# A two-layer perceiver kernel on eight cores: where the branch body that runs stands in each engine's program

## Chip, cores and metric

The kernel runs on all 8 cores of one Trainium2 chip. The metric is the device time in microseconds (us) of one execution, taken on the slowest of the eight cores. Each core handles 2 of the 16 sequences, 128 token rows in all, and no core talks to another.

## What is computed

The reference adds six blocks to a stream of 16 x 64 tokens of width 512, each on the layer norm of the stream. The first one concerns this change:

```python
x = x + _L0_xattn_ref(_layernorm(x), ctx_1024, mask_BxS2_ik0, ...)   # attention over 1601 context rows, beside a gated feed-forward
x = x + _L0_attn_ref(_layernorm(x), ...)     # causal attention, 16 heads
x = x + _L0_ffn_ref(_layernorm(x), ...)      # token mix with the previous token, squared relu
x = x + _L1_xattn_ref(_layernorm(x), ...)    # attention over three looked-up context rows
x = x + _L1_attn_ref(_layernorm(x), ...)     # attention inside blocks of 64
x = x + _L1_ffn_ref(_layernorm(x), ...)      # ternary weights, gelu
...
sim = jnp.where((mask == 0)[:, None, None, :], -jnp.inf, sim)   # in _L0_xattn_ref: only rows with mask 1 are attended to
mask_BxS2_ik0 = jnp.where(_validS2, 0, 1)                        # in the inputs: 1 only from row _lenS2 on, at least 1201
```

The mask admits only rows at the end of the 1601, so with the inputs given all but the last 400 rows are masked out. The kernel does not take that for granted: it looks at the mask on the chip and has code for both cases.

## The kernel before

**Stages.** Every core streams 42 weight blocks of 1 MB each through a ring of seven places in SBUF (three more places are added later). SyncE issues these loads in the order of a list `UNITS`, and waits before each one until the former tenant of its place has been read. ("q" 0 and 1, "ffg" 0, "ffa" 0, "ffg" 1, ... come first; the last 400 context rows of each of the two sequences and their transposes are loaded between them.) Most products are done in two bf16 parts: GpSimd computes the low part of a weight block (L1603), which is why it waits for weight loads, and VectorE the low part of an activation. "Lowering" below means such an instruction of GpSimd.

**The branch.** VectorE tests whether any of the first rows has a mask of 1 and writes a flag (L1191). TensorE, ScalarE and VectorE each load that flag into a register (`value_load`, L675, L968, L1319) and then pass two conditional bodies, one behind the other:

```python
with pe.If(head_used > 0):
    path("full", steps_full())
with pe.If(head_used < 1):
    path("short", steps_short())
```

`path(name, steps)` writes one engine's instructions of a list of steps. `steps_full` handles four pieces of the context per sequence, `steps_short` only the last. With the inputs given the flag is 0, so the first body is jumped over and the second one runs. SyncE and GpSimd have no branch.

**The short path**, in the order of TensorE: ("ffg", 0) is 16 fp32 products written as 32 matmuls (L499); ("kv", 0) is the key-value product of sequence 0 from its transposed context `cT` (L565); then ("ffa", 0), ("kv", 1), the transposes of the keys ("kt", L576), the rest of the gated feed-forward mixed with the score maxima ("max", L587), exponentials and value products (L605 to L617). VectorE scales the kv results (L1236), forms the hidden state (L1294) and its low parts (`hlow`, L1301), sums the weight magnitudes (`gsum`, L1147), gets the threshold over TensorE (`gamma`, L511), ternarises four weight blocks (L1159 and L1164), normalises the attention output (`oT`, L1278 and L1284). The last product of the path, ("xo", 0 and 1), is L655 on TensorE, 16 matmuls. ScalarE applies silu to the ffg results (L955) and exponentiates.

**The tail** is everything behind the two bodies: VectorE takes statistics of the accumulated sum (L1102) and normalises (L1114), TensorE turns the result (L464), and five more layers follow. The first long VectorE operation there is the addition of a bias row to the stream, L1350.

Of the kernel before, what the change touches and what calls it, by code (L numbers as in the profile page):

```python
# [51 lines left out]
def rows_of(c):  # L52
    return WIDE if c == 0 else CHUNK // 4
# [66 lines left out]
def steps_short():  # L120

    start = [("ffg", 0), ("kv", 0, TAIL, 0, 0), ("ffa", 0), ("kv", 1, TAIL, 1, 1), ("kt", 0, TAIL, 0, 0), ("ffg", 1),
             ("kt", 1, TAIL, 1, 1), ("ffa", 1)]
    scores = [("max", b, TAIL, b, j, 0, 1) for b in range(NB) for j in range(8)]
    scores.insert(10, ("shift", 0, 1))
    values = []
    tiles = [(b, kt, half) for b in range(NB) for kt in range(4) for half in range(2)]
    for n in range(len(tiles) + 2):
        if n < len(tiles):
            b, kt, half = tiles[n]  # L130
            values.append(("exp", b, TAIL, b, kt, half, n))
        if n >= 2:
            b, kt, half = tiles[n - 2]
            values.append(("pv", b, TAIL, b, kt, half, n - 2, kt == 0, kt == 3))

    wide = [("ffg", 2), ("ffa", 2), ("ffg", 3), ("ffa", 3)]
    scores = weave(scores, wide, 3)
    narrow = [("ff2", i) for i in range(4)]
    low_hidden = [("hlow", i) for i in range(1, 4)]
    gsum, gamma, thr, *tern = [[step] for step in TERNARY_STEPS]  # L140
    return (start + scores + [("table",)] + SUMS[:1] + values[:2] + SUMS[1:2] + narrow[:1] + SUMS[2:3] + [("shift", 1, 1)] + values[2:4]
            + low_hidden + SUMS[3:] + values[4:6] + gsum + values[6:8] + gamma + thr + tern[0] + [("window",)] + values[8:10] + tern[1] + values[10:12]
            + narrow[1:2] + tern[2] + values[12:] + tern[3] + narrow[2:] + [("rows",), ("xo", 0), ("xo", 1)])


def steps_full():

    order = [(n, i) for i in range(4) for n in ("ffg", "ffa")] + [("hlow", i) for i in range(1, 4)] + [("ff2", 0)] + SUMS\
        + TERNARY_STEPS + [("ff2", i) for i in range(1, 4)]
    n, g = 0, 0  # L150
    for b in range(NB):
        for c in range(CHUNKS):
            order += [("kv", b, c, c, n), ("kt", b, c, c, n)]
            order += [("max", b, c, c, j, c, CHUNKS) for j in range(8)]
            n += 1
        order.append(("shift", b, CHUNKS))
        tiles = [(c, kt, half) for c in range(CHUNKS) for kt in range(4) for half in range(2)]
        for i in range(len(tiles) + 2):
            if i < len(tiles):
                c, kt, half = tiles[i]  # L160
                order.append(("exp", b, c, c, kt, half, g + i))
            if i >= 2:
                c, kt, half = tiles[i - 2]
                order.append(("pv", b, c, c, kt, half, g + i - 2, i - 2 < 2, i - 2 >= len(tiles) - 2))
        g += len(tiles)
    return order + [("rows",), ("window",), ("xo", 0), ("xo", 1)]


def weave(many, few, lead):

    out = list(many[:lead])
    rest = many[lead:]
    at = 0
    for i, item in enumerate(few):
        out.append(item)
        until = (i + 1) * len(rest) // len(few)
        out += rest[at:until]
        at = until
    return out + rest[at:]
# [72 lines left out]
def build(nc, a, out):  # L252
    ctx = ExitStack()
    with ctx:
# [205 lines left out]
        def _(pe):  # L460
# [212 lines left out]

            pe.wait_ge(flag_ready, 1)
            head_used = pe.value_load(flag[0:1, 0:1], min_val=0, max_val=1)  # L675
            with pe.If(head_used > 0):
                path("full", steps_full())
            with pe.If(head_used < 1):
                path("short", steps_short())


            def take(key, high=True):
# [185 lines left out]
        def _(act):  # L868
# [8 lines left out]
            def load_context(n, natural, b, c):  # L877

                R, s0 = rows_of(c), start_of(c)
                for kt in range(loads_of(c)):  # L880
                    w = R if c == 0 else CHUNK
                    act.dma_start(cT[n % 2][:, :, kt * R:kt * R + w], a["ctx_t"][b][:, :, s0 + 100 * kt:s0 + 100 * kt + w])\
                        .then_inc(ctx_in[n % 2], 16)
                    act.dma_start(cN[natural][0:R, kt:kt + (1 if c == 0 else 4), :],
                                  a["ctx"][b * SCTX + s0 + 100 * kt:b * SCTX + s0 + 100 * kt + w]
                                  .rearrange("(t r) d -> r t d", r=R)).then_inc(nat_in[natural], 16)
# [16 lines left out]
            def path(name, steps):  # L903
                bk = paths[name]

                def kv(b, c, slot_, n):
                    if name == "full":
                        if c == 0:

                            act.wait_ge(mrow_in, 16 * (b + 1))  # L910
                            if b:
                                bk.wait_freed(act, ("kt", b - 1, CHUNKS - 1))
                            act.dma_start(mrow[96:97], a["mask_rows"][b:b + 1]).then_inc(mrow_in, 16)

                        if n < 2:
                            act.wait_ge(ctx_in[n], 16)
                            act.wait_ge(nat_in[n], 16)
                        else:
                            bk.wait_ready(act, ("kv",) + divmod(n - 2, CHUNKS))
                        act.wait_ge(stats_done, NB + n)  # L920
                        load_context(n, 0, b, c)

                def kt_(b, c, slot_, n):
                    key = "kt", b, c
                    R = rows_of(c)
                    bk.wait_ready(act, key)
                    src = psum[0:XD, bk.at[key][0], 0:4 * R]
                    copy(KA[0:64, slot_, 0:4 * R], src)
                    copy(KA[64:128, slot_, 0:4 * R], src).then_inc(bk.high(key), 1)

                def exponent(b, c, slot_, kt, half, n):
                    key = "exp", n
                    R = rows_of(c)
                    if n == 0:
                        act.wait_ge(bias_ready, 1)
                    if n >= 4:
                        act.wait_ge(pv_done, n - 3)
                    bk.wait_ready(act, key)
                    t = 16 * b + 4 * c + kt
                    act.activation(PT[0:R, n % 4, :], psum[0:R, bk.at[key][0], :], ACT.Exp, bias=key_bias[0:R, t:t + 1])\  # L940
                        .then_inc(bk.freed(key), 1)

                def pv(b, c, slot_, kt, half, n, first_, last_):

                    if last_:
                        act.wait_ge(pv_done, n + 1)
                        bank = psum[:, bk.at["ot", b, half][0]]
                        copy(sums[64 * half:64 * half + 64, b], bank[64 * (1 - half):64 * (1 - half) + 64]).then_inc(sums_copied, 1)

                def gate(i):  # L950
                    key = "ffg", i
                    if i >= 2:
                        bk.wait_freed(act, ("ffa", i - 2))
                    bk.wait_ready(act, key)
                    act.activation(silu[:, i % 2], psum[:, 5], ACT.Silu).then_inc(bk.freed(key), 1)  # L955

                def load_rows():

                    act.dma_start(rows[:], a["rows"].rearrange("(o r) d -> o r d", o=1).to_broadcast([P, 4, D])).then_inc(rows_loaded, 16)

                do = {"kv": kv, "kt": kt_, "exp": exponent, "pv": pv, "ffg": gate, "abs": abs_sum, "rows": load_rows,
                      "table": lambda: act.activation(warm[0:1], ident[0:1, 0:1], ACT.Exp)}
                for step in steps:
                    if step[0] in do:
                        do[step[0]](*step[1:])

            act.wait_ge(flag_ready, 1)
            head_used = act.value_load(flag[0:1, 0:1], min_val=0, max_val=1)  # L968
            with act.If(head_used > 0):
                path("full", steps_full())  # L970
            with act.If(head_used < 1):
                path("short", steps_short())

# [106 lines left out]
        def _(dve):  # L1082
# [234 lines left out]

            dve.wait_ge(flag_ready, 1)
            head_used = dve.value_load(flag[0:1, 0:1], min_val=0, max_val=1)  # L1319
            with dve.If(head_used > 0):  # L1320
                path("full", steps_full())
            with dve.If(head_used < 1):
                path("short", steps_short())


            c = Chain(dve, dve_step)
# [405 lines left out]
```

## Time and profile before

| what | us |
|---|---|
| runs of the kernel, median (lowest to highest of 3) | 292.6 (292.2 to 294.57) |
| span of the profiled execution on its slowest core, core 4 | 288.2 |
| spans of the eight cores in that execution | 278.5 to 288.2 |
| busy on core 4: TensorE matmuls, VectorE, GpSimd, ScalarE | 228.6, 195.9, 116.2, 72.7 |

The span runs from the first to the last instruction of one core. The median of the timed runs lies 4.4 us above the profiled span; that is launch and end, which the span leaves out. PE is TensorE's matmuls, PEld its weight loads, DVE is VectorE, ACT is ScalarE, POOL is GpSimd and SP is SyncE. A name with a q (SPq, ACTq, DVEq, PEldq) is that engine's sequencer, which waits, branches and issues DMAs. In a row of the timeline come the start, the duration, the engine, the line, the operation with its tiles and shapes and the count, and in brackets how long the engine was idle before it and what ended that. "issue" in that place means that the profile shows nothing that the engine waited for.

### The profile page before, as it was taken

What the parts mean: (1) busy time and instruction counts of PE and PEld (TensorE: products, weight loads), DVE (VectorE), ACT (ScalarE), POOL (GpSimd) and SP (SyncE); (2) the same over time, 40 slices, a digit from 0 to 9 for tenths busy, and PEclk for the clock granted to TensorE, in tenths of its full rate; (3) what the DMA queues carried; (4) which work ended last, traced back from release to release, by engine and by line L of the source; (5) the groups of instructions that cost most, each with busy time, mean ns of one, the idle gap of its engine ahead of it and who ended that gap; (6) DMA issues with size and microseconds to landing.
All of it is one profiled execution on the core that took longest, in us unless ns stands there. A gap on an engine that the chain in (4) does not pass through costs nothing.

```text
span 288.2 us, 4734 instructions; the slowest of 8 cores (278.5 to 288.2 us)
## 1 busy us (share of the span) xinstructions
PE 228.6 (79%) x1955; PEld 163.5 (57%) x1955; DVE 195.9 (68%) x322; ACT 72.7 (25%) x117; POOL 116.2 (40%) x76
## 2 busy tenths in 40 slices
PE   7391799999789971969197879828983997999895
PEld 5391799996334431448065666528562956655552
DVE  1624525856789999469968365994998867655294
ACT  2111102109715500013011754201002112232450
POOL 8800014971492774079704224640891090000000
PEclk9688699999979995799958989995996999999999
DMA  3999999999862480399996121811970000000000
GB/s 101 318 266 222 347 317 327 346 339 332 343 250 98 150 313 24 123 366 339 248 327 239 27 121 58 306 80 35 365 330 0 2 0 2 2 2 0 1 2 36
DMA packets 9924, 51.20 MB, mean 178 GB/s; under 512 B 1606, under 2 KB 2632, under 8 KB 4392
## 3 DMA queue, kind: packets, MB, share of 16 engines
q1 hardware_dynamic: 9224, 48.46, 49.5%
q10 hardware_dynamic: 432, 1.57, 1.7%
q0 software_dynamic: 240, 0.79, 1.4%
q8 instruction: 18, 0.29, 0.4%
q14 instruction: 10, 0.08, 0.1%
HBM read 50.55 MB, written 0.26 MB: 176 GB/s over the span
## 4 chain that ended last, share of the span: by engine, by line
PE 48%; DVE 39%; issue 8%; DMA 2%; ACT 2%; DVEq 0%; SPq 0%
PE psum L480 10%; PE psum L499 9%; DVE ternary L1159 6%; PE psum L655 4%; DVE X L1350 4%; PE psum L491 4%; DVE small L1095 3%; PE psum L464 3%; PE psum L836 2%; PE psum L565 2%; PE psum L862 2%; DVE scratch L1278 2%; PE psum L517 2%; DMA win<-in_gamma 2%; DVE scratch L1391 2%
## 5 line engine op out<-in xcount | busy, mean ns | idle before, releaser
L1603 POOL TENSOR_TENSOR low<-ring 128x2048 bf16<-128x2048 f32 x20 | 76.8, 3848 | 105.8 <-DMA ring<-in_weights 65.9
L517 PE MATMUL psum<-ident 128*128 128x256 bf16 x295 | 39.2, 296 | 1.6 <-POOLq L1569 1.6
L517 PEld LDWEIGHTS psum<-ident 128*128 128x128 bf16 x295 | 31.0, 106 | 9.8 <-issue 1.8
L499 PE MATMUL psum<-yTf,ring 128*128 128x128 f32 x192 | 25.7, 299 | 8.4 <-issue 7.6
L499 PEld LDWEIGHTS psum<-yTf,ring 128*128 128x128 f32 x192 | 25.1, 214 | 9.0 <-issue 8.9
L480 PE MATMUL psum<-yT,ring 128*128 128x128 bf16 x320 | 21.5, 227 | 2.3 <-ACT yT L870 2.3
L870 ACT ACTIVATE scratch<-psum 128x512 bf16<-128x512 f32 (+4 forms) x23 | 12.2, 540 | 43.7 <-PE psum L464 12.8
L480 PEld LDWEIGHTS psum<-yT,ring 128*128 128x128 bf16 x320 | 19.9, 102 | 3.6 <-issue 3.1
L1603 POOL TENSOR_TENSOR scratch<-ring 128x2048 bf16<-128x2048 f32 x4 | 16.8, 4192 | 9.6 <-DMA ring<-in_weights 9.6
L617 PE MATMUL psum<-scratch 100*128 100x512 f32 x32 | 17.3, 635 | 0.0
L655 PE MATMUL psum<-scratch,oT 128*128 128x512 f32 x16 | 9.5, 761 | 7.5 <-DVE oT L1284 7.5
L1164 DVE SCALAR_TENSOR_TENSOR ternary<-ring,small,ternary 128x2048 bf16<-128x2048 f32 x5 | 15.0, 2994 | 0.1
L940 ACT ACTIVATE scratch<-psum,key_bias 100x512 f32<-100x512 f32 x16 | 10.9, 687 | 13.5 <-PE psum L607 13.5
L464 PE MATMUL psum<-ident,ybuf 128*128 128x128 f32 x20 | 4.1, 343 | 12.7 <-DVE ybuf L1114 9.1
L491 PE MATMUL psum<-ring,scratch 128*128 128x512 bf16 x48 | 11.8, 386 | 1.7 <-ACT scratch L870 1.7
L1350 DVE TENSOR_TENSOR X<-X,rows 128x512 f32<-128x512 f32 x2 | 12.6, 6304 | 0.0
L1159 DVE TENSOR_SCALAR ternary<-ring,small 128x2048 bf16<-128x2048 f32 x5 | 11.9, 2384 | 0.3 <-DVE oT L1284 0.2
L655 PEld LDWEIGHTS psum<-scratch,oT 128*128 128x128 f32 x16 | 3.9, 251 | 12.8 <-issue 12.8
L1102 DVE BATCH_NORM_STATS2 small<-psum 128x6 f32<-128x512 f32 x4 | 2.8, 698 | 12.1 <-PE psum L491 7.3
L1333 DVE TENSOR_TENSOR scratch<-psum,scratch 128x512 bf16<-128x512 f32 x7 | 4.8, 691 | 8.7 <-ACT scratch L870 8.6
L464 PE MATMUL psum<-ident,scratch 128*128 128x128 f32 x24 | 4.7, 331 | 7.6 <-DVE scratch L1474 5.8
L464 PEld LDWEIGHTS psum<-ident,ybuf 128*128 128x128 f32 x20 | 2.7, 171 | 13.9 <-DVE ybuf L1114 10.0
(220 smaller groups left out, 430.9 us busy)
## 6 DMA issues: line engine op xcount, KB each, us to landing
ring<-in_weights SPq DMA_DIRECT2D x36, 1024.0 KB, 11.2
scratch<-in_weights SPq DMA_DIRECT2D x6, 1024.0 KB, 14.9
scratch<-in_ctx SPq DMA_DIRECT2D x2, 800.0 KB
scratch<-in_ctx_t SPq DMA_DIRECT2D x2, 800.0 KB, 21.9
rows<-in_rows ACTq DMA_DIRECT2D x1, 1024.0 KB, 5.3
scratch<-in_mu ACTq DMA_DIRECT2D x2, 256.0 KB, 13.7
X<-in_x SPq DMA_DIRECT2D x1, 256.0 KB, 3.3
win<-in_gamma SPq DMA_DIRECT2D x1, 256.0 KB, 6.2
```

Source lines behind the costliest of these rows:

```text
L464: ins = pe.transpose(bank[:, k * P:(k + 1) * P], src[:, k * P:(k + 1) * P], ident[:])
L480: ins = pe.matmul(bank[:, sl], w[:, k, sl], x[:, k, :], start=at + m + k == 0 and part != 1, stop=at == 2 and m == KC - 1 and k == KC - 1 ...
L491: ins = pe.matmul(bank, x[:, k, :], w[:, k, :], start=first and n == 0 and k == 0, stop=last and n == 2 and k == KC - 1)
L499: ins = pe.matmul(bank[:, m * P:(m + 1) * P], whole(key)[:, k, m * P:(m + 1) * P], yTf[:, k, :], start=k == 0, stop=k == KC - 1)
L517: pe.matmul(bank[:, 0:2 * P], still[:, 0:P], still, start=True, stop=True)
L617: ins = pe.matmul(psum[:, 3 + 2 * b + half, :], kvs[0:R, slot_, kt, XD * (1 - half):XD * (3 - half)], PT[0:R, n % 4, :], start=first_, sto ...
L655: ins = pe.matmul(psum[:, 7], xT[:, k, :], whole(key)[:, k, :], start=False, stop=key == ("xo", 1) and k == KC - 1)
L870: return act.activation(dst, src, ACT.Copy)
L1159: c.link(dve.tensor_scalar(ternary[:, 4 * w + i], whole((("fc", "proj")[w], i)), nthr[:, w:w + 1], None, ALU.is_lt))
L1164: dve.scalar_tensor_tensor(out=t, in0=whole((("fc", "proj")[w], i)), scalar=thr[:, w:w + 1], in1=t, op0=ALU.is_gt, op1=ALU.subtract)\
L1350: dve.tensor_tensor(X[:], X[:], rows[:, 2 * n], ALU.add).then_inc(x_biased, 1)
L1603: pool.tensor_tensor(low_of(unit), whole(unit), high_of(unit), ALU.subtract).then_inc(pool_low, 1)
```

## The change

On each of the three engines there is now one conditional branch in place of two. The body that runs when the flag is 0 (short) stands right behind it; the other body (full) stands behind that. The short body ends in an unconditional jump over the full body to the tail, and its first instruction is a prefetch hint that names this jump. The steps themselves, their order and every wait inside the bodies are the same.

```diff
             pe.wait_ge(flag_ready, 1)
             head_used = pe.value_load(flag[0:1, 0:1], min_val=0, max_val=1)
-            with pe.If(head_used > 0):
+            pe.br_cond(head_used > 0, "pe_full", "pe_short")
+            with nc.body("pe_short", valid_engines=[mybir.EngineType.PE]):
+                ahead = pe.mark_branch_hint_location()
+                path("short", steps_short())
+                pe.br("pe_tail").branch_hint(ahead)
+            with nc.body("pe_full", valid_engines=[mybir.EngineType.PE]):
                 path("full", steps_full())
-            with pe.If(head_used < 1):
-                path("short", steps_short())
+                pe.br("pe_tail")
+            nc.switch_bb("pe_tail")
```

The same edit stands in the programs of ScalarE (`act`) and VectorE (`dve`).

TensorE before, at the place between its two bodies. The first two rows are the end of the full body, the last four the start of the short one:

```order
L617 MATMUL psum<-scratch 128x512 x3
L655 MATMUL psum<-scratch,oT 128x512 x8
L676 UNCONDITIONAL_BRANCH
L678 COMPARE_AND_BRANCH
L499 MATMUL psum<-yTf,ring 128x128 x16
L565 MATMUL psum<-win,scratch 100x128 x16
L499 MATMUL psum<-yTf,ring 128x128 x16
L565 MATMUL psum<-win,scratch 100x128 x16
```

These rows stand some 240 rows of matmuls behind the first conditional branch, which jumps to the second.

TensorE now, at the same flag:

```order
L675 TENSOR_LOAD flag
L675 ISA x2
L676 COMPARE_AND_BRANCH
L678 BRANCH_PREFETCH_HINT
L499 MATMUL psum<-yTf,ring 128x128 x16
L565 MATMUL psum<-win,scratch 100x128 x16
L499 MATMUL psum<-yTf,ring 128x128 x16
L565 MATMUL psum<-win,scratch 100x128 x16
```

The short body follows its branch with the hint between them, and the rows of the full body have moved behind the short one's jump.

VectorE before, at the end of the short body (the last ternarisation) and the start of the tail (the statistics of the sum):

```order
L1284 TENSOR_TENSOR oT<-psum,scratch 64x4x64 x4
L1159 TENSOR_SCALAR ternary<-ring,small 128x2048
L1164 SCALAR_TENSOR_TENSOR ternary<-ring,small,ternary 128x2048
L1322 UNCONDITIONAL_BRANCH
L1102 BN_STATS small<-psum 128x6
```

VectorE now, at the end of the short body (line numbers of this engine are 10 higher by the edits above it):

```order
L1294 TENSOR_TENSOR oT<-psum,scratch 64x4x64 x4
L1169 TENSOR_SCALAR ternary<-ring,small 128x2048
L1174 SCALAR_TENSOR_TENSOR ternary<-ring,small,ternary 128x2048
L1334 UNCONDITIONAL_BRANCH
L1304 TENSOR_TENSOR hid<-psum,scratch 128x512 x4
```

What follows the short body in the program is now the full body; the tail is reached by the jump.

## Rows read from the trace of the kernel before

**Rows 1.** Span and mean granted TensorE clock of the slowest core

```profile
core 4: 288.2 us, clock 0.905
```

**Rows 2.** Timeline of TensorE on core 4, 18 to 50 us

```profile
19.32 3.74 PE L499 MATMUL psum<-yTf,ring 128*128 128x128 f32 x32
30.68 5.18 PE L499 MATMUL psum<-yTf,ring 128*128 128x128 f32 x32 [7.63 <-issue]
35.70 3.66 PE L565 MATMUL psum<-win,scratch 128*100 128x128 f32 x32
...
42.77 3.66 PE L565 MATMUL psum<-win,scratch 128*100 128x128 f32 x32
```

**Rows 3.** Waits of VectorE and ScalarE, core 4: us in total, times, longest us

```profile
DVE scratch L1236 <- issue: 5.7, 1, 5.7
...
ACT L955 <- issue: 7.4, 1, 7.4
```

**Rows 4.** Flag loads and branches, core 4: duration ns min/median/max, first and last start us

```profile
L675 PEldq TENSOR_LOAD <-flag x1: 493/493/493, 20.9 to 20.9; - x1
...
L1320 DVEq COMPARE_BRANCH  x1: 72/72/72, 37.3 to 37.3; - x1
...
L1322 DVEq COMPARE_BRANCH  x1: 50/50/50, 43.8 to 43.8; - x1
```

**Rows 5.** DMA queue, 24 to 30.65 us, core 4: packets, MB, share of 16 engines

```profile
q8 instruction: 1, 0.02, 1.3%
```

**Rows 6.** Loads of cT 0 (L1552) and of block ("ffa", 0): issue, then time to landing

```profile
L1552 SPq DMA_DIRECT2D scratch<-in_ctx_t x1: 8034/8034/8034, 8.4 to 8.4; - x1
...
DMA to landing us min/median/max: 25.2/25.2/25.2
...
16.43 3.25 SPq L1541 DMA_DIRECT2D ring<-in_weights  x1
...
DMA to landing us min/median/max: 20.0/20.0/20.0
```

**Rows 7.** Stretches of core 4: us, busy (count) of PE, PEld, DVE, ACT, POOL, PEclk, DMA share, GB/s

```profile
23.05:30.65 7.60, 0.00 (x1) 0.00 (x0) 2.85 (x8) 1.19 (x2) 0.00 (x0) 0.74 1.04 225
30.65:33.20 2.55, 2.52 (x12) 2.55 (x13) 1.45 (x3) 1.28 (x1) 0.00 (x0) 0.50 1.06 409
...
46.50:81.40 34.90, 31.60 (x313) 24.99 (x311) 24.02 (x39) 15.93 (x22) 19.78 (x19) 1.00 0.95 344
```

**Rows 8.** Timeline of core 4, 75 to 124 us: low part, lowering, threshold, last product

```profile
75.79 12.49 POOL L1603 TENSOR_TENSOR low<-ring 128x2048 bf16<-128x2048 f32 x3 [9.55 <-DMA ring<-in_weights]
...
76.20 4.09 DVE L1301 TENSOR_TENSOR yTf<-hid 128x512 bf16<-128x512 f32 x1
...
80.50 0.35 PE L511 MATMUL psum<-small,ones 128*128 128x1 f32 x2 [2.91 <-DVE small L1147]
...
114.06 9.51 PE L655 MATMUL psum<-scratch,oT 128*128 128x512 f32 x16 [7.49 <-DVE oT L1284]
```

**Rows 9.** Timeline of core 1, 74 to 122 us: low part, threshold, last product

```profile
74.56 0.69 DVE L1301 TENSOR_TENSOR yTf<-hid 128x512 bf16<-128x512 f32 x1
...
75.78 0.28 PE L511 MATMUL psum<-small,ones 128*128 128x1 f32 x2
...
112.08 9.88 PE L655 MATMUL psum<-scratch,oT 128*128 128x512 f32 x16 [11.99 <-DVE oT L1284]
```

**Rows 10.** The bias row's addition on core 4, then on core 0

```profile
130.60 11.92 DVE L1350 TENSOR_TENSOR X<-X,rows 128x512 f32<-128x512 f32 x1
...
128.33 2.53 DVE L1350 TENSOR_TENSOR X<-X,rows 128x512 f32<-128x512 f32 x1
```

**Rows 11.** The end of the short path, core 4: VectorE's last two, DMA 114 to 124 us

```profile
116.38 2.35 DVE L1164 SCALAR_TENSOR_TENSOR ternary<-ring,small,ternary 128x2048 bf16<-128x2048 f32 x1
...
123.61 0.70 DVE L1102 BATCH_NORM_STATS2 small<-psum 128x6 f32<-128x512 f32 x1 [4.87 <-PE psum L655]
...
DMA  0000000000000000000000590589996999996999
```

More of the change, by code:

```diff
@@ L968, in _ @@
             head_used = act.value_load(flag[0:1, 0:1], min_val=0, max_val=1)
-            with act.If(head_used > 0):
+            act.br_cond(head_used > 0, "act_full", "act_short")
+            with nc.body("act_short", valid_engines=[mybir.EngineType.Activation]):
+                ahead = act.mark_branch_hint_location()
+                path("short", steps_short())
+                act.br("act_tail").branch_hint(ahead)
+            with nc.body("act_full", valid_engines=[mybir.EngineType.Activation]):
                 path("full", steps_full())
-            with act.If(head_used < 1):
-                path("short", steps_short())
+                act.br("act_tail")
+            nc.switch_bb("act_tail")
             def bank_of(key):
@@ L1319, in _ @@
             head_used = dve.value_load(flag[0:1, 0:1], min_val=0, max_val=1)
-            with dve.If(head_used > 0):
+            dve.br_cond(head_used > 0, "dve_full", "dve_short")
+            with nc.body("dve_short", valid_engines=[mybir.EngineType.DVE]):
+                ahead = dve.mark_branch_hint_location()
+                path("short", steps_short())
+                dve.br("dve_tail").branch_hint(ahead)
+            with nc.body("dve_full", valid_engines=[mybir.EngineType.DVE]):
                 path("full", steps_full())
-            with dve.If(head_used < 1):
-                path("short", steps_short())
+                dve.br("dve_tail")
+            nc.switch_bb("dve_tail")
             c = Chain(dve, dve_step)
```

## The prediction, made before the change was run

> **What bounds the kernel now.** I read the spans of the cores first: core 4 is the slowest and sets the time, 288.2 us [rows 1]. The argument is made on it, and against its span; the median of the runs, 292.6 us, lies 4.4 us above that, and I take these 4.4 us as unchanged.
>
> Next I looked for idle time that nothing explains, because a jump to code that isn't there would look like that. TensorE's timeline has one such hole: its queries end at 19.32 + 3.74 = 23.06 us, and the first matmul of the short path starts at 30.68, after 7.63 us of "issue" [rows 2]. VectorE has one of 5.7 us and ScalarE one of 7.4 us, each once, ahead of the first operation of the short path [rows 3]. The branch records confirm what they are: on VectorE the first conditional branch runs at 37.3 us and the second one, which is its target, at 43.8, 6.5 us later, though the instruction itself took 72 ns [rows 4]. TensorE's sequencer loaded the flag at 20.9 us, two us before its matmuls ran out, and in the hole lies a transfer on an instruction queue [rows 5]. So in this kernel the first jump waits for its target to be fetched by DMA, and the DMA engines are full meanwhile: their share is 1.04 from 23.05 to 30.65 us, and still 0.95 from 46.5 to 81.4 [rows 7].
>
> Then I asked what else is late at these places. TensorE's order is ("ffg", 0), ("kv", 0), ("ffa", 0), ("kv", 1). The product ("kv", 0) reads the transposed context cT 0. That load is issued at 8.4 us and lands 25.2 us later, at 33.6 [rows 6]; before the change the product starts at 35.70 [rows 2]. So most of the 7.63 us is covered by a load. Later the stream of weights runs at the DMA engines' limit to 81 us [rows 7], and no engine can make that shorter. Behind it VectorE is busy almost without a break to the last product at 114.06 us [rows 8], partly slowed by GpSimd.
>
> **The change, part by part.**
>
> *The hole on TensorE.* With the short body right behind the branch, ("ffg", 0) follows the queries at 23.1 us and needs 3.74 us, as the same 32 matmuls did at 19.32 [rows 2]. TensorE is then idle from 26.8 to 33.6 us, where cT 0 lands. ("kv", 0) starts 35.70 - 33.6 = 2.1 us earlier. It doesn't keep all of that. In the hole of before the granted clock fell to a mean of 0.74, and the next 2.55 us ran at 0.50, the lower level of 1.2 GHz [rows 7]; ("ffg", 0) took 5.18 us in place of 3.74 [rows 2]. An idle stretch of 6.8 us will do about the same, only the product that pays is now ("kv", 0): 3.66 + 1.44 = 5.10 us. It ends at 33.6 + 5.1 = 38.7 in place of 35.70 + 3.66 = 39.36: 0.7 us earlier. Block ("ffa", 0), issued at 16.43, landed 20.0 us later, at 36.4 [rows 6], so it holds up nothing. Everything of TensorE behind it moves by 0.7 us. Bounds: 0 where the loads come later, 2.1 us where the clock stays up.
>
> *The holes on VectorE and ScalarE.* VectorE reaches its branch at 37.3 us [rows 4] and would go on within 1 us. Its first operation reads the result of ("kv", 0), which comes at 38.7: the hole closes to about 1 us, and what is late next is TensorE. ScalarE only needs to be in time for silu of ("ffg", 0). Both stay behind TensorE, so I put them at nothing. Their cover is the load of cT 0.
>
> *Further down.* At 75.79 us GpSimd begins three lowerings, when a weight block lands; VectorE's third hlow starts at 76.20 and takes 4.09 us, where on core 1 it starts 0.16 us ahead of the lowering, at 74.56, and takes 0.69 [rows 8, 9]. The block's landing doesn't move, as the weight stream is at its limit. Moved by 0.7 us, hlow starts at 75.5, ahead of GpSimd, and saves 3.4 us. The threshold then comes 0.7 + 3.4 = 4.1 us earlier, at 76.4, close to the 75.78 of core 1. Little of it reaches the end of the path: core 1 has its threshold 80.50 - 75.78 = 4.72 us before core 4, and its last product 114.06 - 112.08 = 1.98 us before [rows 8, 9], a share of 0.42. The rest is lost in the same collisions of VectorE and GpSimd. So 4.1 x 0.42 = 1.7 us. Bounds: 0.42 x 0.7 = 0.3 us if hlow still meets the lowering, and 4.1 if all of it gets through.
>
> *The new jump.* It stands at the end of the short body. On TensorE it stands behind 16 matmuls that take 9.51 us from 114.06 on [rows 8]; the sequencer ran about two us ahead at the flag, so the fetch can start before they end. On VectorE the last operation starts at 116.38 and takes 2.35 us, and the tail's first operation waits for TensorE until 123.61, idle for 4.87 us [rows 11]. The DMA engines show nothing for the first half of 114 to 124 us [rows 11]. Even an unhinted fetch of 6.5 us, as under full load, would end at 116.4 + 6.5 = 122.9. I take 0; the other ends are a loss of 6.5 us, if neither hint nor cover holds, and, as nothing new can come earlier here, no gain.
>
> *Hint and branches.* One branch goes and one hint and one jump come. At 50 to 72 ns each [rows 4] that is 0.1 us, hidden in TensorE's idle time.
>
> Sum on core 4: 288.2 - 1.7 = 286.5 us, and 292.6 - 1.7 = **290.9 us** for the runs.
>
> **A rule that speaks against the hint.** The instruction transfer in the hole is one packet of 0.02 MB [rows 5]. The Trainium skill ("Runtime: NRT & Kernel Launch", section on instruction fetch mechanics) says that an engine holds two lines of instructions and prefetches only in sequence, and that a jump out of this window stalls until its target is fetched. Before the change the trace agrees: 6.5 us on VectorE [rows 4]. By that rule a hinted page far ahead must push out a line that is needed sooner, or be gone when the jump comes; these are two of the rivals below.
>
> **The rivals.**
>
> *The hole was the path (faster).* If the order of loads didn't matter, TensorE's 7.63 us would come back whole: 292.6 - 7.6 = 285.0. Against it stands the landing of cT 0 at 33.6 [rows 6]. Chance 0.05.
>
> *A collision falls away (faster).* On core 4 the bias row's addition takes 11.92 us beside GpSimd, on core 0 2.53 [rows 10]. If the new timing spared all slow cores that, 9.4 us would go; but eight cores throw separately and the slowest counts, so I take half: 292.6 - 1.7 - 4.7 = 286.2. Chance 0.12.
>
> *The hinted page pushes out the next one (slower).* Place: TensorE crosses into its next instruction block during ("kv", 0) or ("ffa", 0), with the DMA engines full. Price: one more fetch of the hole's size, 7.6 us, less the 0.7 gained: 6.9 later. At the share of 0.42 that is 2.9 us, in full 6.9; I take 4, 296.6 us. It decides if the hole reappears inside the short path, that is from more than 0.7 us of new "issue" before ("kv", 1) ends. For it: the rule above. Against it: straight-line code shows no such hole in the trace. Chance 0.08.
>
> *The hint does not hold (no change of sign).* The tail is then fetched at the jump. VectorE and TensorE have the cover named above; what is left is 0 to 1.5 us, so 291 to 292.5. Chance 0.10.
>
> *Worse collisions.* The same lottery the other way, some 2 to 4 us: 293 to 295.5. Chance 0.05.
>
> **How the numbers follow.** The forecast, 290.9 with its bounds 288.5 (all 4.1 us) and 292.6, has 0.60. A measurement of this kernel can tell about 1%, 2.9 us, from no change. Faster by more than that (below 289.7): 0.05 + 0.12 + a tenth of the forecast's 0.60, rounded to 0.23. Slower (above 295.5): most of the 0.08, and a little of the collisions, 0.09. Between them 0.68. The range from 287.5 to 294.5 cuts into both fast rivals and leaves out the slow one, together about 0.2.
>
> **What would show it.** Right: no "issue" ahead of ("ffg", 0) on TensorE, a new idle stretch ahead of ("kv", 0) that ends with the landing of cT 0 at 33 to 34 us, ("kv", 0) taking about 5 us, ("kv", 1) ending about 0.7 us earlier, and no idle "issue" at the start of the tail. The step on hlow is right if it takes 0.7 us on core 4 and the threshold comes at 76 to 77 us. The prediction is wrong if ("kv", 0) starts well before 33 us, if a hole of 5 us or more stands inside the short path or at the start of the tail, or if the last product starts earlier by more than 4 us.

## The result, and the profile after

The changed kernel took 291.13 us (median of 20 executions, 287.07 to 295.1) beside 294.49 us for the kernel before (20 executions, 291.7 to 302.95). The ratio is 0.9876, with a 95% interval of 0.9835 to 0.9916. Forecast was 290.9, a gain of 1.7 us; what came is nearer to 3.4 us. That the time itself lies 0.2 us from the forecast is luck: with more executions the kernel before moved from 292.6 to 294.49 us, and the step that was to bring the 1.7 us didn't happen. Ratios here compare only executions within some 1.5% of their kernel's fastest, which leaves out most of those in which a core lost the collision told of below, so medians of all executions stand beside them; counts of core spans leave out three executions with a granted clock under 0.8.

The slowest core of the profiled execution is now core 1, with a granted clock of 0.840 (0.897 before), and core 4, which set the time before [rows 1], is 9.4 us shorter:

```profile
core 1: 285.2 us, clock 0.840
...
core 4: 278.8 us, clock 0.913
```

TensorE on core 4, timeline from 18 to 50 us, answers to [rows 2]. The columns are start, duration, engine, line, operation, and in brackets the idle time ahead:

```profile
17.83 7.20 PE L499 MATMUL psum<-yTf,ring 128*128 128x128 f32 x63
30.91 6.08 PE L565 MATMUL psum<-win,scratch 128*100 128x128 f32 x32 [5.88 <-DMA scratch<-in_ctx_t]
36.82 3.74 PE L499 MATMUL psum<-yTf,ring 128*128 128x128 f32 x32
40.39 3.66 PE L565 MATMUL psum<-win,scratch 128*100 128x128 f32 x32
```

The queries and ("ffg", 0) are now one row: 17.83 + 7.20 = 25.0 us. The hole of 7.63 us is gone, and a wait of 5.88 us for the load of cT 0 stands in its place. Context product 0 starts with that load and takes 6.08 us instead of 3.66. The load itself landed at 30.77 us on this core, 2.8 us earlier than before, which the change doesn't explain: over the eight cores it landed at 32.6 us in the mean, and at 32.4 before. Why the product is longer is told by two windows of core 4 (us, busy time of PE, PEld, DVE, ACT and POOL, then PEclk, DMA share, GB/s):

```profile
26.50:30.90 4.40, 0.00 (x0) 0.03 (x1) 2.00 (x4) 0.00 (x0) 0.00 (x0) 0.78 1.07 338
30.90:36.80 5.90, 5.89 (x32) 5.90 (x33) 4.14 (x18) 0.00 (x0) 0.00 (x0) 0.59 1.02 398
```

Through the product the granted clock is 0.59 of full speed in the mean, so most of it ran at the lower level of 1.2 GHz, behind a stretch in which TensorE did nothing.

VectorE's two jumps on core 4 (duration in ns, first and last start) answer to [rows 4]:

```profile
L1330 DVEq COMPARE_BRANCH  x1: 55/55/55, 34.5 to 34.5; - x1
...
L1334 DVEq COMPARE_BRANCH  x1: 69/69/69, 115.1 to 115.1; - x1
```

The conditional branch has no second one 6.5 us behind it. No engine shows "issue" ahead of its first operation of the short path, where [rows 3] had 5.7 and 7.4 us.

The low part and the threshold on core 4, 72 to 90 us, answer to [rows 8]:

```profile
72.03 11.61 POOL L1618 TENSOR_TENSOR low<-ring 128x2048 bf16<-128x2048 f32 x3 [9.51 <-DMA ring<-in_weights]
...
72.91 7.27 DVE L1311 TENSOR_TENSOR yT<-hid 128x512 bf16<-128x512 f32 x2
...
80.10 4.08 DVE L1311 TENSOR_TENSOR yTf<-hid 128x512 bf16<-128x512 f32 x1
...
84.39 0.56 PE L511 MATMUL psum<-small,ones 128*128 128x1 f32 x2 [8.88 <-DVE small L1157]
```

Here the forecast failed. The steps hlow didn't slip ahead of GpSimd: two took 7.27 us together and the third 4.08, and the threshold came at 84.39, later than the 80.50 of before. GpSimd's first lowering began at 72.03, 3.8 us earlier than before, because its weight block had landed earlier too. The core became faster all the same.

Its last product, the end of the path and the bias row's addition answer to [rows 8, 10, 11]:

```profile
115.11 2.35 DVE L1174 SCALAR_TENSOR_TENSOR ternary<-ring,small,ternary 128x2048 bf16<-128x2048 f32 x1
119.93 0.70 DVE L1112 BATCH_NORM_STATS2 small<-psum 128x6 f32<-128x512 f32 x1 [2.47 <-PE psum L655]
...
127.62 0.95 POOL L1649 DMA_INDIRECT win<-in_ctx,row_of  x1 [0.30 <-issue]
...
128.27 0.68 DVE L1365 TENSOR_TENSOR X<-X,rows 128x512 f32<-128x512 f32 x1
128.87 0.94 POOL L1649 DMA_INDIRECT win<-in_ctx,row_of  x1 [0.30 <-issue]
...
129.83 3.62 POOL L1618 TENSOR_TENSOR low<-ring 128x2048 bf16<-128x2048 f32 x1
```

The tail starts behind a wait for TensorE alone, so the new jump costs nothing there. The addition takes 0.68 us where it took 11.92. Before, three cores of the profiled execution had 11.86 to 11.92 us at this place, and of the eight cores now none has more than 4.67. The change doesn't touch this code, which lies 90 us behind the hole.

### The profile page after: what moved, and what is told of

Same layout as the page of the kernel before. It is cut to its first block, busy times and chain, and to the rows that moved or that the text cites. A ratio compares the mean times of both kernels' runs of the same rounds, so it can differ in the third digit from the quotient of the medians.

```text
span 285.2 us, 4736 instructions; the slowest of 8 cores (274.1 to 285.2 us)
## 1 busy us (share of the span) xinstructions
PE 246.7 (86%) x1955; PEld 175.1 (61%) x1955; DVE 182.0 (64%) x322; ACT 72.8 (26%) x117; POOL 114.9 (40%) x76
## 4 chain that ended last, share of the span: by engine, by line
PE 53%; DVE 29%; DMA 8%; issue 5%; SPq 3%; ACT 2%; DVEq 0%
PE psum L480 14%; DMA scratch<-in_ctx_t 8%; DVE ternary L1169 6%; PE psum L491 5%; PE psum L655 5%; PE psum L499 4%; PE psum L517 4%; PE psum L565 4%; DVE small L1105 3%; PE psum L841 2%; PE psum L867 2%; DVE scratch L1288 2%; PE psum L464 2%; DVE ternary L1174 2%; DVE scratch L1465 1%
## 5 line engine op out<-in xcount | busy, mean ns | idle before, releaser
L1618 POOL TENSOR_TENSOR low<-ring 128x2048 bf16<-128x2048 f32 x20 | 74.6, 3735 | 104.1 <-DMA ring<-in_weights 68.0
L517 PE MATMUL psum<-ident 128*128 128x256 bf16 x295 | 42.0, 310 | 1.6 <-POOLq L1584 1.6
L517 PEld LDWEIGHTS psum<-ident 128*128 128x128 bf16 x295 | 32.4, 111 | 11.4 <-issue 2.5
L480 PE MATMUL psum<-yT,ring 128*128 128x128 bf16 x320 | 24.7, 246 | 2.3 <-ACT yT L875 2.3
L480 PEld LDWEIGHTS psum<-yT,ring 128*128 128x128 bf16 x320 | 23.1, 112 | 3.7 <-issue 3.2
L617 PE MATMUL psum<-scratch 100*128 100x512 f32 x32 | 19.2, 699 | 0.0
L565 PE MATMUL psum<-win,scratch 128*100 128x128 f32 x64 | 10.3, 339 | 6.3 <-DMA scratch<-in_ctx_t 6.3
L565 PEld LDWEIGHTS psum<-win,scratch 128*100 128x100 f32 x64 | 10.0, 222 | 6.5 <-issue 6.5
L1105 DVE SCALAR_TENSOR_TENSOR small<-small 128x1 f32<-128x1 f32 x14 | 10.5, 747 | 0.5
L480 PE MATMUL psum<-yT,low 128*128 128x128 bf16 x128 | 10.3, 245 | 0.0
L1169 DVE TENSOR_SCALAR ternary<-ring,small 128x2048 bf16<-128x2048 f32 x5 | 9.8, 1952 | 0.3 <-DVE oT L1294 0.2
```

The source lines that it names most:

```text
L480: ins = pe.matmul(bank[:, sl], w[:, k, sl], x[:, k, :], start=at + m + k == 0 and part != 1, stop=at == 2 and m == KC - 1 and k == KC - 1 ...
L517: pe.matmul(bank[:, 0:2 * P], still[:, 0:P], still, start=True, stop=True)
L565: ins = pe.matmul(psum[0:R, at, kt * P:(kt + 1) * P], cT[n % 2][:, k, kt * R:(kt + 1) * R], wkv[:, k, :], start=k == 0, stop=k == KC - 1)
L617: ins = pe.matmul(psum[:, 3 + 2 * b + half, :], kvs[0:R, slot_, kt, XD * (1 - half):XD * (3 - half)], PT[0:R, n % 4, :], start=first_, sto ...
L1105: c.link(dve.scalar_tensor_tensor(out=t, in0=y, scalar=h, in1=y, op0=ALU.mult, op1=ALU.mult))
L1169: c.link(dve.tensor_scalar(ternary[:, 4 * w + i], whole((("fc", "proj")[w], i)), nthr[:, w:w + 1], None, ALU.is_lt))
```

## The experiments

Two theories stood at the start. **Theory L**: the gain arises at the bias row's addition, which either meets GpSimd's last three lowerings or doesn't. **Theory S**: the gain is the hole at the start of the short path, carried to the end. Later runs asked about the jump, the hint, and which engine's hole counts. All twelve, with three groups that each share a chip and its executions of the kernel before:

| kernel | median of all, us (n) | before, same chip (n) | ratio, 95% interval | spans of cores over 286 us |
|---|---|---|---|---|
| b_guard | 285.47 (12) | 288.04 (35) | 1.0009, 0.9967 to 1.0051 | 2 of 96 |
| a_guard | 283.90 (12) | 288.04 | 0.9961, 0.9926 to 0.9996 | 0 of 96 |
| a_clash | 285.18 (13) | 288.04 | 1.0010, 0.9954 to 1.0066 | 2 of 104 |
| straight | 288.46 (12) | 288.04 | 1.0036, 0.9970 to 1.0101 | 7 of 88 |
| after_again | 287.90 (13) | 288.22 (17) | 0.9943, 0.9883 to 1.0003 | 11 of 104 |
| a_nohint | 287.38 (6) | 288.22 | 0.9849, 0.9771 to 0.9927 | 3 of 48 |
| pe_only | 287.45 (6) | 288.22 | 0.9876, 0.9808 to 0.9944 | 6 of 48 |
| da_only | 287.31 (6) | 288.22 | 0.9852, 0.9780 to 0.9923 | 2 of 48 |
| b_far_hint | 288.43 (10) | 288.82 (35) | 1.0095, 1.0045 to 1.0145 | 9 of 80 |
| a_guard_2 | 284.83 (12) | 288.82 | 0.9974, 0.9931 to 1.0018 | 0 of 88 |
| b_guard_2 | 285.38 (12) | 288.82 | 0.9978, 0.9928 to 1.0028 | 2 of 96 |
| after_third | 284.38 (12) | 288.82 | 0.9976, 0.9929 to 1.0024 | 2 of 96 |

The kernel before had 26 of 272, 12 of 136 and 31 of 280 core spans over 286 us in the three groups, 10% together. The ratios of the three kernels with six executions rest on two or three of them each.

### The wait that takes the collision away

One line on GpSimd, ahead of its last lowerings, in the kernel before (b_guard) and the changed one (a_guard):

```diff
+            pool.wait_ge(x_biased, 1)
             lows_until(UNITS[-1])
```

> The kernel before, with one wait more: GpSimd starts its last lowerings only when VectorE has added the first bias row to X. Theory L (the gain arises at that addition, which on cores 1, 3 and 4 of the kernel before took 11.86, 11.86 and 11.92 us beside three lowerings, and at most 4.67 us on any core of the changed one): 2.5 to 4.5 us faster than the kernel before, ratio 0.985 to 0.991, with the addition under 1 us to 3 us on all cores. Theory S (the gain comes from the hole at the start of the short path, 2.1 us of it kept to the end): same as before, ratio 0.997 to 1.003.

> The changed kernel with the same wait on GpSimd. Theory L: the changed kernel already escapes, so the wait adds little: 0.984 to 0.990 of the kernel before, and within 0.4% of the other kernel with this wait. Theory S: as the changed kernel (0.988), and 1% faster than the kernel before with this wait.

Core 3 of b_guard, 124 to 145 us, has the addition ahead of the lowerings:

```profile
128.30 0.95 POOL L1634 DMA_INDIRECT win<-in_ctx,row_of  x1 [0.27 <-issue]
128.69 0.68 DVE L1350 TENSOR_TENSOR X<-X,rows 128x512 f32<-128x512 f32 x1
129.45 3.59 POOL L1603 TENSOR_TENSOR low<-ring 128x2048 bf16<-128x2048 f32 x1 [0.21 <-DVE X L1350]
```

In all 32 core traces of the two guarded kernels (with the repeats) the addition takes 0.68 to 3.71 us. The median of all executions falls by 2.6 us in the old layout and 4.1 in the new one. The ratios missed what theory L expected: 1.0009 for b_guard, 0.9961 for a_guard. The wait doesn't make an undisturbed execution faster, it makes disturbed ones rare: 2 of 96 core spans over 286 us, against 26 of 272.

> The kernel before with GpSimd's wait, once more. Theory L: median 1 to 4 us below the kernel before, at most 3% of the core spans over 286 us (about 9% before). If the wait is worth nothing: median within 0.5 us of the kernel before, 9% of the core spans over 286 us.

> The changed kernel with GpSimd's wait, once more, beside the next. Theory L with a direct gain of some 0.5 us at the context products: mean span of a core 0.1 to 1 us less than in the next one, slowest core 0.3 to 2 us less, no addition over 5 us in either; median 1 to 5 us below the kernel before.

The repeat gives 3.4 and 4.0 us at the median. Changed against unchanged, both with the wait, differ by 1.6 us in the first pair and 0.55 in the second; the median span of a core by 0.1 us (279.6 and 279.5), and then by none to speak of (279.5 and 279.6). So where the addition can't collide, the change brought 1.6 and 0.55 us on the slowest core, the second of which twelve executions can't tell from none, and about nothing on a typical core.

### A collision forced on every core

```diff
+            pool.wait_ge(y_ready, 2)
             lows_until(UNITS[-1])
```

> The changed kernel, GpSimd held until VectorE's normalisation ahead of the first bias row is through, so that its last three lowerings start just ahead of that addition on every core. Theory L: the addition takes 8 to 12 us on all cores, and the gain goes: ratio to the kernel before 0.998 to 1.010. Theory S: the addition is long, but the end moves by under 1 us: ratio 0.986 to 0.992.

This missed. The wait was over before GpSimd's three indirect DMAs were, so it held nothing: the addition took 11.86 us on one core, 4.3 to 4.7 on three, and 0.68 to 3.41 on four. It is evidence for neither theory.

### The changed kernel twice more

> The changed kernel once more, on the chip of the next three. Theory L: 1.5 to 4 us less than the kernel before at the median of all executions; of the spans of the single cores under 5% lie more than 5 us above their mean, where the kernel before had about 10%; the mean span of a core falls by only 0.3 to 1.2 us. Theory S: the mean span of a core falls as much as the slowest one, by 2 to 3 us.

> The changed kernel a third time, on one chip with the two guarded ones. Without the wait the additions of 11.9 us are there on 0 to 3 of 8 cores: median 0 to 2.5 us below the kernel before, mean core span 0.2 to 1 us less, and 1 to 4 us above the guarded changed kernel.

On the second chip the change brought 0.3 us at the median, on the third 4.4. The median span of a core fell by 0.3 us (279.9 to 279.6) and by 1.2 (280.6 to 279.4). Both gains at the median lie outside what was expected (1.5 to 4 us, and 0 to 2.5). What differs is the collision. In after_again two cores of eight lost it; core 2, 124 to 145 us:

```profile
129.13 0.95 POOL L1649 DMA_INDIRECT win<-in_ctx,row_of  x1 [0.30 <-issue]
129.45 11.92 DVE L1365 TENSOR_TENSOR X<-X,rows 128x512 f32<-128x512 f32 x1
130.10 3.62 POOL L1618 TENSOR_TENSOR low<-ring 128x2048 bf16<-128x2048 f32 x1
...
133.65 3.61 POOL L1618 TENSOR_TENSOR scratch<-ring 128x2048 bf16<-128x2048 f32 x1
...
137.21 3.60 POOL L1618 TENSOR_TENSOR low<-ring 128x2048 bf16<-128x2048 f32 x1
```

In after_third none did. So the changed kernel hasn't escaped the collision: it can still lose it, and then looks like the kernel before.

### Which engine's hole counts

pe_only has the new layout on TensorE and the old one on VectorE and ScalarE; da_only is the other way round. The edits are those of the change, for one or two engines.

> The new layout on TensorE alone; VectorE and ScalarE as before. By the prediction TensorE's hole is the one that counts: context product 0 starts 0.1 to 0.3 us behind its load (2.1 us behind it before), the normalisation of kv 0 on VectorE still waits for its own body at 43.9 us, so kv 1 ends 0 to 0.7 us earlier, mean core span 0 to 0.8 us less than before. If VectorE's hole counts as well, nothing is gained here: within 0.2 us of the kernel before.

> The new layout on VectorE and ScalarE, TensorE as before. By the prediction their holes are covered: context products as before, mean core span within 0.3 us of the kernel before. If VectorE's hole counts: 0.5 to 2 us less. By theory L its median over all executions may lie anywhere from 1% below to 0.5% above the kernel before, as the phase of the bias row's addition falls.

Da_only first. Core 1, TensorE's hole and what VectorE then waits for (timelines, 18 to 50 and 30 to 50 us):

```profile
30.49 5.44 PE L499 MATMUL psum<-yTf,ring 128*128 128x128 f32 x32 [7.84 <-issue]
35.77 3.66 PE L565 MATMUL psum<-win,scratch 128*100 128x128 f32 x32
...
39.46 0.69 DVE L1241 TENSOR_TENSOR scratch<-psum,small 100x512 f32<-100x512 f32 x1 [3.82 <-PE psum L565]
```

VectorE no longer waits for a fetch, it waits 3.82 us for the product. The mean end of context product 1 is 47.0 us, against 46.6 in the kernel before. So VectorE's and ScalarE's holes were covered, as the forecast said. Its threshold comes later, at 85.2 us in the mean against 81.1, and yet the last product ends 0.8 us earlier (122.4 against 123.2). The median span of a core, too, is 0.8 us shorter (279.1 against 279.9), more than the 0.3 expected, and none of its eight profiled cores lost the collision.

Pe_only ends context product 1 at 44.5 us in the mean, 2.1 us earlier than the kernel before, where at most 0.7 was expected, and the earliest of all; why it beats the full change here stays open. On all eight cores hlow then slips ahead of GpSimd, and the threshold comes at 74.7 to 76.4 us. That is what the forecast wanted, in full, on every core. The last product ends 1.4 us earlier in the mean (121.8 against 123.2), and then three cores lose the collision. Core 0 (timelines of VectorE from 70 us, of all engines from 124 us):

```profile
74.29 0.69 DVE L1306 TENSOR_TENSOR yTf<-hid 128x512 bf16<-128x512 f32 x1
...
75.84 0.16 DVE L1158 TENSOR_SCALAR small<-psum 128x1 f32<-128x1 f32 x1 [0.79 <-PE psum L511]
...
128.38 11.92 DVE L1355 TENSOR_TENSOR X<-X,rows 128x512 f32<-128x512 f32 x1
129.03 3.62 POOL L1608 TENSOR_TENSOR low<-ring 128x2048 bf16<-128x2048 f32 x1
```

The early threshold is lost on TensorE. Its last product on this core, then the same product on core 4 of the changed kernel, where the threshold came at 84.39 (timelines, and windows with PEclk third from the end):

```profile
111.86 9.72 PE L655 MATMUL psum<-scratch,oT 128*128 128x512 f32 x16 [12.02 <-DVE oT L1289]
111.80:121.50 9.70, 9.64 (x17) 4.10 (x18) 4.43 (x4) 0.00 (x0) 0.00 (x0) 0.73 0.40 146
```

```profile
112.79 7.11 PE L655 MATMUL psum<-scratch,oT 128*128 128x512 f32 x16 [1.08 <-DVE oT L1294]
112.70:119.90 7.20, 7.11 (x18) 3.21 (x19) 4.46 (x4) 0.00 (x0) 0.00 (x0) 1.00 0.17 56
```

On the early core TensorE is through with its earlier products, waits 12.02 us for VectorE, and does the last product at a mean granted clock of 0.73. On the late core it waits 1.08 us, keeps the full clock, and is 2.6 us faster.

Its median span of a core is 280.1 us, against 279.9 before: on a typical core the gain at the start is worth nothing at the end. The slowest core's median lies 0.8 us lower, which six executions can't tell from none.

### The jump and its hint

In straight no branch is left: the body for a full mask is taken out of the three programs.

```diff
-            pe.br_cond(head_used > 0, "pe_full", "pe_short")
...
+            path("short", steps_short())
```

> The changed kernel without any branch: only the body for the mask of this input stands in each program, and the body for a full mask is left out. If the jump over the far body at the end of the path costs nothing (its fetch lies beside the last products): same as the changed kernel, 0.985 to 0.991 of the kernel before. If it costs: 1 to 3 us less than the changed kernel, 0.977 to 0.984.

It came out at neither: 288.46 us, no better than the kernel before on its chip, with 7 of 88 core spans over 286 us. (A_clash, whose wait held nothing, had 285.18 us there with the jump.) Its median core span, 279.9 us, lies 0.2 us below the kernel before. Without a jump nothing is gained, so the jump costs nothing that can be seen.

A_nohint leaves out the three prefetch hints:

```diff
-                ahead = pe.mark_branch_hint_location()
-                pe.br("pe_tail").branch_hint(ahead)
+                pe.br("pe_tail")
```

> The changed kernel without its three prefetch hints. If the hints fetch the page behind the far body ahead of the jump: no packet of the instruction queue near the jump with the hint, one here, and this kernel 0 to 0.5 us slower (the fetch lies beside the last products). If they do nothing here: the packets lie at the same places, mean core span within 0.5 us of the changed kernel.

The time doesn't tell the two apart (287.38 and 287.90 us). The instruction queues do. From 112 to 124 us on core 0, TensorE's (q8) and the one of VectorE and ScalarE (q14): first with the hint (after_again), then without (a_nohint); columns are packets, MB and share of the DMA engines' time:

```profile
q8 instruction: 1, 0.02, 0.5%
q14 instruction: 2, 0.02, 0.3%
```

```profile
q8 instruction: 2, 0.03, 1.1%
q14 instruction: 2, 0.02, 0.6%
```

From 23 to 112 us both have four packets on q8 on this core. So the hint saves TensorE one fetch behind the jump, and on the other two engines the count is the same.

B_far_hint takes the hint to where a fetch does hurt. It keeps the old order, full body first, with one branch per engine and a hint well ahead of it:

```diff
+            ahead = pe.mark_branch_hint_location()
             queries(0)
...
-            with pe.If(head_used > 0):
+            pe.br_cond(head_used < 1, "pe_short", "pe_full").branch_hint(ahead)
```

> The order of the kernel before (full-mask body first, the body taken here behind it) with one branch per engine and a prefetch hint for that far jump: on TensorE at 12.8 us, on ScalarE ahead of its first copy at 12 us, on VectorE at 20.2 us, 10 to 17 us ahead of the jump. If a hint fetches the page of the target: a packet of the instruction queue appears within 2 us of the hint on each engine, and the idle times before the path (7.6 us on TensorE, 5.7 on VectorE, 7.4 on ScalarE in the kernel before) shrink to under 0.5 us. If it does nothing visible: packets at the jump, idle times 5 to 8 us as before.

Core 4, the first operation behind the far jump on TensorE, ScalarE and VectorE (timelines):

```profile
25.12 3.81 PE L499 MATMUL psum<-yTf,ring 128*128 128x128 f32 x32 [1.39 <-issue]
31.71 5.37 PE L566 MATMUL psum<-win,scratch 128*100 128x128 f32 x32 [2.78 <-DMA scratch<-in_ctx_t]
...
31.65 1.28 ACT L961 ACT_TABLE_LOAD   x1 [6.68 <-issue]
...
37.12 0.69 DVE L1247 TENSOR_TENSOR scratch<-psum,small 100x512 f32<-100x512 f32 x1 [0.87 <-PE psum L566]
```

Neither answer fits all three engines. ScalarE, too, has one branch in place of two here, so the merging alone takes no hole away. VectorE's hole is gone on all eight cores, TensorE's shrinks from over 7 to between 1.0 and 3.9 us, and ScalarE's stays at 6.7 to 7.7. Context product 1 ends 1.8 us earlier in the mean (44.8 against 46.6 in the kernel before), nearly all that pe_only gains. The end doesn't follow: the median of all executions is 288.43 against 288.82 us, the ratio 1.0095, and the median span of a core 281.2 against 280.6. That is a second kernel in which an earlier start of the path buys nothing.

## Why the prediction was right or wrong, step by step

**The hole on TensorE: right in kind, a little mis-sized.** ("ffg", 0) follows the queries, context product 0 starts 0.14 us behind its load in the mean of eight cores (3.5 before), and VectorE's and ScalarE's holes close. One sign of being wrong did come up: the product started well before 33 us on core 4, at 30.91. The wait for the load is there, but the forecast took the landing of one execution, 33.6, as fixed. The product pays with the clock, 6.08 us on core 4 where 5.10 was worked out. ("kv", 1) should end 0.7 us earlier; in the profiled execution it is 0.5 in the mean of eight cores (46.6 to 46.1), and 1.1 over the 24 cores of three profiled kernels with the old layout against 48 of six with the new one (46.66 to 45.53).

**VectorE and ScalarE at nothing: right.** Da_only shows the cover: a wait of 3.82 us for the product in place of the fetch.

**Hlow and the threshold: wrong, and this step carried the sum.** The threshold should come 4.1 us earlier, because hlow moves and the weight block's landing doesn't. The landing moved as well: over the same 24 and 48 cores the first lowering starts 0.7 us earlier (75.2 to 74.4) and the first hlow 1.2 us (76.1 to 74.9), the third hlow is slowed on 13 of the 24 and on 33 of the 48, and the threshold comes at 82.4 us in both. More than that, the share of 0.42 with which a threshold was to reach the end was read off two cores, and it doesn't hold.

Take all 112 core traces of the study: on 40 the threshold comes before 80 us (mean 76.7), on 47 after 84 (mean 86.2). The last product starts at 112.7 and 114.8 us in the mean, and ends at 122.3 in both groups. Part of the 9.5 us between the groups goes to VectorE's later collisions: the first ternarisation takes 9.0 us in the early group and 4.0 in the late one. The 2.1 us that are left go to the clock. On all 40 early cores TensorE has waited 7.5 to 12.9 us ahead of the last product, which then runs at a mean granted clock of 0.70 to 0.83 and takes 8.5 to 10.2 us. On 41 of the 47 late ones it has waited 2.1 us at most, and the product runs at 1.00 and takes 7.1. The forecast counted this price at context product 0 and left it out here. No run moves the threshold alone, so this is a comparison of cores, and two cores differ in much besides the one thing one looks at.

**The new jump and the hint at nothing: right.** Straight and a_nohint show no time for either. That the tail would be fetched at the jump, a rival, seems to be so on VectorE, whose queue shows as many packets with the hint as without, and its wait for TensorE hides it.

**A collision falls away: named as a rival with 0.12, and the larger part of the difference seems to lie here.** Ten profiled kernels run without b_guard's wait, 80 cores. On 14 the addition takes over 8 us, and their span is 285.9 us in the mean; on the other 66 it is 279.7. So a core that loses is 6.2 us longer, and the slowest of eight sets the time. The forecast put half of 9.4 us on it, 4.7, for the whole kernel.

The two collisions hang together, and not as the forecast had it. With a threshold before 80 us 11 of 31 of these cores lose the addition; with one after 84 none of 29. What links them is the last ternarisation, whose end frees a place in the ring. Core 0 of pe_only (timelines of VectorE and GpSimd):

```profile
114.18 2.35 DVE L1169 SCALAR_TENSOR_TENSOR ternary<-ring,small,ternary 128x2048 bf16<-128x2048 f32 x1
...
121.56 3.60 POOL L1608 TENSOR_TENSOR low<-ring 128x2048 bf16<-128x2048 f32 x1 [10.19 <-DMA ring<-in_weights]
125.32 1.19 POOL L1639 DMA_INDIRECT win<-in_ctx,row_of  x1 [0.17 <-issue]
```

The ternarisation ends at 116.53 us, SyncE issues the next load at 116.56, it lands at 121.42, and GpSimd lowers that block and goes on to its indirect DMAs. (The search for the window isn't what they wait for: it has been over for 35 us or more on every core.) With a late threshold the last ternarisation ends 2.1 us later in the mean (119.5 against 117.4) and the indirect DMAs start 2.7 us later (129.7 against 127.0), while the addition starts 1.8 us earlier (128.2 against 130.0). So it is through before the lowerings begin. A core that wins at hlow becomes exposed at the addition.

How the 3.4 us divide is not wholly settled. Measured is that the last product ends 0.8 us earlier in the new layout (123.0 us over 24 cores, 122.2 over 48), and that the two kernels whose context product 1 ends 1.8 to 2.1 us earlier gain nothing at the end on a typical core. For the rest the collision would have to be rarer. A core over 286 us stands in 51 of 86 executions of the kernel before and in 9 of 25 of the changed one (the two repeats), which points that way; the addition starts behind GpSimd's first indirect DMA, where it can lose, on 19 of those 24 cores and on 23 of the 48. But the two repeats differ between themselves as much, 7 of 13 and 2 of 12, and straight, with the same early start, has 6 of 11. On the chip of the result itself only one execution of each was traced. The 4.4 us between span and median, which the forecast took as launch and end, are not all that: in every later execution with both numbers the time lies 1.75 to 1.93 us above its longest core, and the rest was a difference between executions.

**The version to keep** is the changed kernel with the wait: 283.90 and 284.83 us where the kernel before had 288.04 and 288.82. The changed kernel alone had 284.38 beside the second of these, so the wait buys evenness, and not a lower best time.

## What to carry to other kernels

When a fetch hole goes, ask what was late at its end anyway: here a load took its place, and the product behind it paid with the clock. The same goes for any step that gets ready early and then waits: here a later product on TensorE gave back at the lower clock what it had won. In a program whose slowest of eight cores sets the time, a collision between two engines decides more than a few microseconds at the start; look for the same instruction with two very different durations across cores, and make one engine wait for the other by a semaphore before judging other edits. A share read off two cores is no slope: take it from many cores, or from a kernel that moves that one step alone.

## What the runs showed of the hardware

- **The addition loses or wins by hundredths of a microsecond.** In core 0 of pe_only it starts at 128.38 us and takes 0.68 us undisturbed; the lowering starts at 129.03, when 0.03 us would be left, and the addition is held until all three lowerings are through, 11.92 us. In two cores of b_far_hint an addition as far behind the first indirect DMA (3.06 and 3.05 us) takes 0.68, with the lowering 0.66 us behind its start. That distance is no chance: on all 14 cores with a long addition an earlier operation of VectorE was held until GpSimd's lowering ahead of the indirect DMAs ended, within 0.02 us, and both engines went on from there. The Trainium skill ("SBUF — State Buffer", section on the two separate sides) says that VectorE, in an operation with two SBUF inputs, and GpSimd take an exclusive lock, and that whoever starts first has it for the whole instruction. The trace agrees that one blocks the other, and not with the order: here the one that the profile shows starting first is held, on 13 of the 14 cores through three instructions of the other. Where the lowering starts only 0.1 to 0.5 us behind it, the addition takes 4.3 to 4.7 us, as long as one lowering holds it.
- **A prefetch hint took the whole hole from one engine and nothing from another.** In b_far_hint VectorE's hint stands at 18.9 to 21.1 us and the jump at 35.3 to 36.8, and its hole is gone; ScalarE's hint stands at 10.6 to 12.0 us, its jump at 22.4 to 24.5, and the hole stays whole. From 9 to 19 us, when the hints of TensorE and ScalarE run, no core moves a packet on an instruction queue, so those pages weren't fetched within 2 us of the hint, which had been one of the two expectations. When a hinted page is fetched, and why the engines differ, stays open.
- **A jump to a page that isn't there cost 5.1 to 8.0 us on the three engines of the kernel before, over its eight cores, while the DMA engines were full, and nothing where another wait lay beside it.** The Trainium skill ("Runtime: NRT & Kernel Launch", section on instruction fetch mechanics) calls prefetch purely sequential and lets a jump out of the window stall until its page is fetched. The holes agree; b_far_hint shows a hint to be an exception, for VectorE in full.
